# Another order of the first steps of a decoder layer: key products, biases, mask and constants

**Profile.** How to read it: one execution, slowest core, us unless ns; L and a number is a source line. 1 busy time by engine, 2 the same in 40 slices (tenths; PEclk the granted TensorE clock), 3 DMA queues, 4 the chain that set the end, 5 groups by cost and what they waited for, 6 DMA issues and landing times.

```text
span 535.2 us, 10956 instructions
## 1 busy us (share of the span) xinstructions
PE 496.5 (93%) x3286; PEld 446.6 (83%) x3286; DVE 367.2 (69%) x1088; ACT 261.7 (49%) x861; POOL 268.9 (50%) x409
## 2 busy tenths in 40 slices
PE   5888999989999899998699999999999999999981
PEld 4667888878888788998598999999999999999970
DVE  4778867857676876448976656766676666676674
ACT  3455577765767567653233444343444334444420
POOL 4553232232332432246357657775667666676564
PEclk9899999999999999999989999999999999999997
DMA  8019930645465826445265566665566666666320
GB/s 231 12 30 352 292 107 12 234 140 168 167 198 175 276 54 252 145 167 177 90 208 198 178 208 213 223 210 204 190 199 218 226 211 225 210 202 219 138 51 1
DMA packets 57536, 93.84 MB, mean 175 GB/s; under 512 B 12143, under 2 KB 49273, under 8 KB 52359
## 3 DMA queue, kind: packets, MB, share of 16 engines
q1 hardware_dynamic: 50231, 80.05, 44.4%
q0 software_dynamic: 5616, 12.82, 7.9%
q10 hardware_dynamic: 1632, 0.27, 0.3%
HBM read 65.64 MB, written 30.32 MB: 179 GB/s over the span
## 4 chain that ended last, share of the span: by engine, by line
PE 34%; POOL 19%; DVE 18%; issue 17%; DMA 5%; ACT 3%; POOLq 1%; ACTq 0%; SPq 0%; DVEq 0%
PE psum_b L1569 6%; PE psum_v L1702 5%; PE psum_a L1668 5%; POOL out L809 4%; POOL routing L805 4%; POOL work L801 3%; POOL work L796 3%; POOL front_then_w_ring L752 3%; DMA weighed_outputs<-work 2%; PE psum_m L1720 2%; DVE routing L1435 2%; PE psum_b L1818 2%; PE psum_m L1569 2%; DVE work L1451 1%; PE psum_c L1689 1%
## 5 line engine op out<-in xcount | busy, mean ns | idle before, releaser
L1024 ACT ACTIVATE front_then_w_ring<-psum_b,front_then_w_ring 128x128 f32<-128x128 f32 x160 | 45.6, 368 | 72.6 <-PE psum_b L1818 72.6
L1024 ACT ACTIVATE front_then_w_ring<-psum_a,front_then_w_ring 128x128 f32<-128x128 f32 x152 | 43.2, 368 | 72.6 <-PE psum_a L1818 72.6
L1818 PEld LDWEIGHTS psum_b<-front_then_w_ring 128*128 128x128 f32 x640 | 74.5, 192 | 0.9
L1818 PE MATMUL psum_b<-front_then_w_ring 128*128 128x128 f32 x640 | 75.1, 275 | 0.0
L1818 PEld LDWEIGHTS psum_a<-front_then_w_ring 128*128 128x128 f32 x608 | 73.2, 198 | 0.9
L1818 PE MATMUL psum_a<-front_then_w_ring 128*128 128x128 f32 x608 | 73.6, 281 | 0.0
L1841 PE MATMUL psum_v<-expert_w,front_then_w_ring 128*128 x320 | 72.6, 380 | 0.2 <-issue 0.2
L912 ACT ACTIVATE work<-psum_a,score_max 128x77 f32<-128x77 f32 x256 | 62.2, 335 | 17.6 <-DVE score_max L1193 17.4
L1841 PE MATMUL psum_c<-expert_w,front_then_w_ring 128*128 x304 | 68.9, 380 | 0.1
L1841 PEld LDWEIGHTS psum_v<-expert_w,front_then_w_ring 128*128 128x128 f32 x320 | 59.5, 191 | 7.5 <-issue 0.4
L1841 PEld LDWEIGHTS psum_c<-expert_w,front_then_w_ring 128*128 128x128 f32 x304 | 56.4, 190 | 7.2 <-issue 0.4
(11 more groups left out here) (249 smaller groups left out, 889.0 us busy)
## 6 DMA issues: line engine op xcount, KB each, us to landing
front_then_w_ring<-in_w1b SPq DMA_DIRECT2D x39, 1028.0 KB
weighed_outputs<-routing SPq DMA_DIRECT2D x16, 1024.0 KB, 6.3
expert_w<-in_w SPq DMA_DIRECT2D x8, 1024.0 KB, 10.4
weighed_outputs<-work SPq DMA_DIRECT2D x37, 128.0 KB, 2.2
token_rows<-front_then_w_ring SPq DMA_DIRECT2D x16, 128.0 KB, 1.8
token_rows<-routing SPq DMA_DIRECT2D x1, 1152.0 KB, 5.3
second_buffers<-in_x SPq DMA_DIRECT2D x4, 256.0 KB, 5.0
front_weights_then_tail<-in_b SPq DMA_DIRECT2D x1, 1024.0 KB, 8.7
```

What stands on the lines that cost most here:

```text
L1024: last = act.activation(hidT[t % 2][:, c, :], src[:, n, q * P:(q + 1) * P], ACT.Gelu, bias=bias[:, c:c + 1])
L1818: last = pe.matmul(dst[:, n, q * P:(q + 1) * P], w1[:, k, c * P:(c + 1) * P], xtT[t % 2][:, k, :], start=(k == 0), stop=(k == KD - 1))
```

**Old kernel.**

| What | Before |
| --- | --- |
| time, median of 3 runs | 536.84 us (535.76 to 541.52) |
| time of the profiled execution | 537.01 us |
| span of the profiled execution | 535.2 us |
| TensorE busy, products | 496.5 us, 93% of the span |
| VectorE busy | 367.2 us, 69% |
| ScalarE busy | 261.7 us, 49% |
| GpSimd busy | 268.9 us, 50% |
| first matmul of the scores starts | 26.22 us |
| first matmul of the loop of steps starts | 37.23 us |

**Task.**

```python
def _layernorm(x, axis=-1, eps=1e-05): ...
def attn(x, ...):                          # x is [2, 1024, 256]
    h = _layer_norm(x, gamma, beta)
    keys = h @ Wk.T + bk
    values = h @ Wv.T + bv
    key_att = keys @ Wka.T + bka
    keys_weight = jnp.exp(key_att / jnp.sqrt(256))
    keys_weight = keys_weight / jnp.cumsum(keys_weight, axis=1)
    pooled_keys = jnp.cumsum(keys_weight * keys, axis=1)
    return pooled_keys * values

def xattn(query, ctx, mask, ...):          # 16 heads of 16, ctx is [2, 77, 256]
    Q, K, V = split(query @ W_q.T), split(ctx @ W_k.T), split(ctx @ W_v.T)
    scores = jnp.where(mask, -jnp.inf, Q @ K.T / 4)
    return merge(nan_to_num(softmax(scores)) @ V) @ W_o.T

def ffn(x, ...):                           # 8 experts of width 1024, the best 2 of each token
    topk_vals, topk_idx = top_k(x @ router_w.T + router_b, 2)
    topk_w = softmax(topk_vals)
    out = x + sum over e of weight_e * (gelu(x @ w1[e].T + b1[e]) @ w2[e].T + b2[e])
    return _layernorm(out) * ln_w + ln_b

x = _layernorm(x + attn(x)); x = _layernorm(x + xattn(x, ctx)); x = _layernorm(x + ffn(x))
```

**Patch.** The second piece (tile 1) is turned and projected in a bank of psum_c instead of psum_m, and the lists of TensorE, ScalarE, VectorE and GpSimd in the prologue are put in another order to go with it. The loads of bk, bka and bv have a semaphore each. GpSimd's tables of the context's keys and the routing constants stand behind the products of pieces 0 and 1, and most of the constants are made at step 10 of the loop. The mask is multiplied on ScalarE instead of VectorE and has a semaphore of its own. The loads of x for piece 2 and of wv are issued before those of the context.

```diff
--- before.py
+++ after.py
@@ -71,6 +71,7 @@
 QUADS = HEADS // 4
 STEPS = CT * QUADS
 GROUPS = TILES // CT
+CONSTS_STEP = 10
 RANKS_STEP = (CHUNKS - 1) * STEPS + 2
 W1_ROW = KD * FF + KF
 RING3 = 3
@@ -398,7 +399,7 @@
             return (pv[:, 0:D], pc[:, 1, 0:D])[t % 2]
 
         def key_psum(p):
-            return (pm if p <= 3 else pb[:, 0, :])[:, 0:tiles_of(p) * D].rearrange("p (k n) -> p k n", k=KD)
+            return (pc[:, 1, :] if p == 1 else pm if p <= 3 else pb[:, 0, :])[:, 0:tiles_of(p) * D].rearrange("p (k n) -> p k n", k=KD)
 
         def x1_psum(p):
             return pb[:, 0, 0:tiles_of(p) * D].rearrange("p (k n) -> p k n", k=KD)
@@ -409,13 +410,13 @@
         def attention_psum(p):
             return pb[:, 1, 0:tiles_of(p) * D].rearrange("p (j d) -> p j d", d=D)
 
-        (consts_in, affine_in, wk_in, wka_in, wv_in, wq_in, late_in, k_evicted, v_evicted, v_in, zeroed, ctx_in, w2_in, b2_in, ln_in, made, mask_made, own_made,
+        (bk_in, bka_in, bv_in, affine_in, wk_in, wka_in, wv_in, wq_in, late_in, k_evicted, v_evicted, v_in, zeroed, ctx_in, w2_in, b2_in, ln_in, made, mask_in, mask_made, own_made,
          ctx_mm, kv_made, h0_ready, hT_mm, hT_ready, k_mm, kT_ready, ka_mm, kexp_ready, key_sum,
          x2_drop_made, x2_pow, ln2_drop, kk_ready, recip_ready, kw_ready, pooled_ready, v_mm, attn_ready, at_mm, sum_ready, x1_ready, x1T_mm, x1T_ready,
          q_mm, qT_ready, s_mm, max_ready, exp_ready, pT_mm, pT_ready, unit_mm, rec_ready, scale_ready,
          merged_ready, mT_mm, mT_ready, o_mm, r2_ready, x2_step, x2_var, x2_rstd_ready, x2_ready, x2T_mm, x2T_ready, lg_mm, lg_ready,
          bka_ready, carry_zero, kept, kept_pool) = (sem(n) for n in (
-             "consts_in affine_in wk_in wka_in wv_in wq_in late_in k_evicted v_evicted v_in zeroed ctx_in w2_in b2_in ln_in made mask_made own_made "
+             "bk_in bka_in bv_in affine_in wk_in wka_in wv_in wq_in late_in k_evicted v_evicted v_in zeroed ctx_in w2_in b2_in ln_in made mask_in mask_made own_made "
              "ctx_mm kv_made h0_ready hT_mm hT_ready k_mm kT_ready ka_mm kexp_ready key_sum "
              "x2_drop_made x2_pow ln2_drop kk_ready recip_ready kw_ready pooled_ready v_mm attn_ready at_mm sum_ready x1_ready x1T_mm x1T_ready "
              "q_mm qT_ready s_mm max_ready exp_ready pT_mm pT_ready unit_mm rec_ready scale_ready "
@@ -465,14 +466,14 @@
             load_x(0)
             load_weights(wka_s, wka, wka_in)
             load_x(1)
+            load_x(2)
+            load_weights(wv_s, wv, wv_in)
             load_weights(ctx_s.rearrange("p k b n -> p k (b n)"), ctxT, ctx_in)
             load_weights(wxk_s, wxk, ctx_in)
+            sp.dma_start(mask_raw, maskT).then_inc(mask_in, 16)
             load_weights(wxv_s, wxv, ctx_in)
-            load_x(2)
-            load_weights(wv_s, wv, wv_in)
+            load_weights(wq_s, wq, wq_in)
             load_x(3)
-            sp.dma_start(mask_raw, maskT).then_inc(ctx_in, 16)
-            load_weights(wq_s, wq, wq_in)
             load_x(4)
             load_weights(wo_s, wo, late_in)
             load_weights(rw_s, rw, late_in)
@@ -643,48 +644,50 @@
             input_rsqrt(0)
             input_rsqrt(1)
             block_owners()
-            input_rsqrt(2)
-            pool.wait_ge(made, MADE)
-            values_times_keys(0)
-            pool.wait_ge(k_evicted, 1)
-            keys_table(0, 0)
-            weigh_keys(0, 0)
-            input_rsqrt(3)
-            keys_table(0, 1)
-            rsqrt(LN2, 0)
-            values_times_keys(1)
-            weigh_keys(1, 0)
-            rsqrt(LN2, 1)
-            input_rsqrt(4)
-            values_times_keys(2)
             pool.memset(x2_zero, 0.0).then_inc(route_consts, 1)
             pool.memset(row0, 0.0).then_inc(route_consts, 1)
             pool.wait_ge(route_consts, 2)
             pool.memset(row0[:, :, 2], float(NOWHERE)).then_inc(route_consts, 1)
-            pool.memset(ones_f, 1.0).then_inc(route_consts, 1)
...
-            pool.tensor_copy(tri, tri_f).then_inc(route_consts, 1)
+            input_rsqrt(2)
+            pool.wait_ge(made, MADE)
+            values_times_keys(0)
+            weigh_keys(0, 0)
+            pool.wait_ge(k_evicted, 1)
+            keys_table(0, 0)
+            rsqrt(LN2, 0)
+            keys_table(0, 1)
+            values_times_keys(1)
+            weigh_keys(1, 0)
+            input_rsqrt(3)
+            rsqrt(LN2, 1)
+            input_rsqrt(4)
+            values_times_keys(2)
+            def routing_constants():
+                pool.memset(ones_f, 1.0).then_inc(route_consts, 1)
...
+                pool.tensor_copy(tri, tri_f).then_inc(route_consts, 1)
+
             def weigh(n):
                 t0, nt = SETS[n]
                 ts = slice(t0, t0 + nt)
@@ -767,6 +770,8 @@
                     input_rsqrt(piece_at("moments", H))
                 if H in (2, 4):
                     keys_table(1, H // 4)
+                if H == CONSTS_STEP:
+                    routing_constants()
                 if H == RANKS_STEP - 2:
                     weigh(0)
                 if H == RANKS_STEP + 2:
@@ -850,9 +855,9 @@
                 with nc.allow_non_contiguous_dma(reason="256 values, one per partition"):
                     act.dma_start(dst[:, :], src.rearrange("(k p) -> p k", p=P)).then_inc(affine_in, 16)
             act.dma_start(wk_s, wk.rearrange("(k p) n -> p k n", p=P)).then_inc(wk_in, 16)
-            for dst, src in ((bk_s, bk), (bka_s, bka), (bv_s, bv)):
+            for dst, src, done in ((bk_s, bk, bk_in), (bka_s, bka, bka_in), (bv_s, bv, bv_in)):
                 with nc.allow_non_contiguous_dma(reason="256 values, one per partition"):
-                    act.dma_start(dst[:, :], src.rearrange("(k p) -> p k", p=P)).then_inc(consts_in, 16)
+                    act.dma_start(dst[:, :], src.rearrange("(k p) -> p k", p=P)).then_inc(done, 16)
             def input_normalise(p):
                 act.wait_ge(LN1["rstd_ready"], p + 1)
                 if p >= 2:
@@ -986,20 +991,23 @@
             input_normalise(0)
             act.wait_ge(affine_in, 2 * 16)
             normalised(0)
-            act.wait_ge(consts_in, 3 * 16)
+            input_normalise(1)
+            act.wait_ge(bka_in, 16)
             act.mul(bka_s[:, :], bka_s[:, :], D ** -0.5).then_inc(bka_ready, 1)
-            input_normalise(1)
+            act.wait_ge(bk_in, 16)
             keys(0)
+            normalised(1)
             act.wait_ge(bka_ready, 1)
             key_weights(0)
+            keys(1)
+            input_normalise(2)
+            key_weights(1)
+            act.wait_ge(mask_in, 16)
+            act.mul(mask_b[0:SC, :], mask_raw, MASKED).then_inc(mask_made, 1)
             context_keys()
-            normalised(1)
+            normalised(2)
             context_values()
-            input_normalise(2)
-            keys(1)
-            key_weights(1)
             x1_features(0)
-            normalised(2)
             queries(0)
             keys(2)
             exponentials(0)
@@ -1384,20 +1392,18 @@
 
             for p in range(3):
                 input_moments(p)
-            dve.wait_ge(consts_in, 3 * 16)
             sum_weights(0)
             invert(0, 0)
-            dve.wait_ge(ctx_in, 4 * 16)
-            dve.tensor_scalar(mask_b[0:SC, :], mask_raw, MASKED, None, ALU.mult).then_inc(mask_made, 1)
             pool_keys(0)
+            dve.wait_ge(bv_in, 16)
             times_values(0)
+            x1_moments(0)
+            sum_weights(1)
+            x1_normalise(0)
+            invert(1, 0)
             input_moments(3)
-            x1_moments(0)
-            x1_normalise(0)
-            sum_weights(1)
-            invert(1, 0)
+            pool_keys(1)
             maximum(0)
-            pool_keys(1)
             times_values(1)
             maximum(1)
             x1_moments(1)
@@ -1545,7 +1551,7 @@
         @block.tensor
         def _(pe):
             def context_keys():
-                pe.wait_ge(ctx_in, 4 * 16)
+                pe.wait_ge(ctx_in, 3 * 16)
                 for c in range(KD):
                     for k in range(KD):
                         last = pe.matmul(pa[:, c, 0:B * SC], wxk_s[:, k, c * P:(c + 1) * P],
@@ -1580,8 +1586,8 @@
                 pe.wait_ge(h0_ready, p + 1)
                 if p >= 4:
                     pe.wait_ge(qT_ready, p - 1)
-                elif p >= 1:
-                    pe.wait_ge(kexp_ready, p)
+                elif p >= 2:
+                    pe.wait_ge(kexp_ready, (1, 3)[p - 2])
                 to_features(key_psum(p), h0(p), tiles_of(p)).then_inc(hT_mm, 1)
 
             def keys(p):
@@ -1781,17 +1787,17 @@
 
             normalised(0)
             keys(0)
+            normalised(1)
             key_weights(0)
+            keys(1)
+            values(0)
+            key_weights(1)
             context_keys()
-            normalised(1)
+            normalised(2)
+            turn_attention(0)
```

(32 more changed lines are left out.)

**Estimate beforehand.** A chain of short steps between engines bounds the first 44 us, TensorE the rest. Savings of 1.4, 1.2 and 1.5 us sum to 4.1, less 0.3: 536.84 - 3.8 gives 533.0 us, range 530.0 to 536.5.

**Effect.** The edit saved 0.5% of the run time.

| What | Before | After |
| --- | --- | --- |
| time, median of 20 runs each | 537.56 us (535.04 to 541.52) | 534.95 us (533.04 to 538.12) |
| ratio to before | | 0.995, 95% interval 0.9928 to 0.9972 |
| time of the profiled execution | 537.01 us | 536.99 us |
| span of the profiled execution | 535.2 us | 535.2 us |
| first matmul of the scores | 26.22 us | 26.14 us |

The kernel is faster by 2.6 us. The two profiled executions have the same span: the one of after is among the slower of its 20. So the profiles are read in stretches here, and the total from all the runs.

The account below looks back on a forecast made before the run.

Parts of the forecast that it names:

- The constants: 1.5 us: GpSimd's constants run from 36.10 us until the weighings start at 39.17 us; moving them returns only part, 1.5 us.
- The biases, 1.4 us: ScalarE's key bias waits on one semaphore joining three small loads; separate semaphores let keys be evicted about 9.1 us, saving 1.4.
- the table behind the weighing, 1.2 us: GpSimd's keys table of 1.22 us stands ahead of the weighing starting at 16.49 us; behind it, 1.2 us is saved.
- What TensorE won would reach the end nearly whole: After the first 44 us TensorE sets the pace, so what the start saves should reach the end nearly whole.
- The 0.3 us taken off for ScalarE: Mask and context values now stand in ScalarE's order before the first token's features; 0.3 us is taken off the saving.
- The path to a slower kernel: Context values evicted about 2.5 us later, small loads hold up values' weighing, step 10 constants delay GpSimd: about 539 us.

**Why the prediction was right, and where it was not.**

The predicted time was 533.0 us, in a range of 530.0 to 536.5 us. The kernel took 534.95 us, with 537.56 before: 2.6 us faster (1.5 to 3.9 by the interval) where 3.8 were forecast. That the time fell in the range is owed in part to the width of the range: of the 2.3 us forecast for the start of the scores (1.4 + 1.2 - 0.3), about 0.6 came.

**Main cause.** Two things make up the gain in the traces. The first is that GpSimd no longer makes its routing constants ahead of the last weighing of the third piece. From VectorE's scan of that piece to TensorE's turn of its attention the kernel took 10.63 us before and 9.07 after. It took 9.06 when only the constants were moved. In the old order it took 10.63 us with nothing changed but the semaphores of the biases, and 10.64 with TensorE kept busy. So the constants are worth 1.57 us. The second is the new order itself, worth about 0.64 us by the start of the scores, which is 26.07 us in the old order with TensorE kept busy, and 26.14 in the changed kernel, less 0.71 us of half clock. This figure is less sure, as it rests on two profiles in which TensorE's first product of the keys started at 7.71 and at 8.15 us. Together they give 2.2 us, within the measured interval.

The timed runs bear out the parts only loosely. The constants alone brought 0.7 us, and the interval (2.7 us faster to 0.6 slower) holds zero. The new order with three of the 18 constants made early, and the others back in front of the loop, brought 2.2 us (0.9 to 3.7). So the timed runs show that the order counts, and how the gain is shared out rests on the traces.

**The constants: 1.5 us.** Right, 1.57 measured. VectorE's second reciprocal was the next thing that the weighing waited for, as the prediction said, so the 3.07 us of constants (36.10 to 39.17 us) returned only in part.

**The biases, 1.4 us, and the table behind the weighing, 1.2 us.** This is the step that failed: the two were added, and little of either reached the scores.
- They overlap. The weighing waited for the later of two chains, the bias by way of the reciprocal, and the context's keys by way of the table. The 1.4 us were right for the eviction of the keys: with the bias semaphores alone it came 1.38 us sooner, counted from the start of the keys' product. But the weighing came at most 0.2 us sooner, as the table stood ahead of it. The table in turn stood in the way for 0.5 us and not 1.2, as VectorE's reciprocal ended at 15.95 us and the weighing started at 16.49. Both together move the weighing to 14.80 us, 1.69 us and not 2.6.
- The moved tables run beside other work. Two copies of two numbers, which VectorE does in 0.17 us, took 1.01 and 1.15 us, each to the end of the table (17.47 and 17.44 us, 21.77 and 21.74 us). The normalise took 0.89 us instead of 0.41 beside GpSimd's next product. All three are on the chain to the first scores, and together they took 2.3 us longer. With the tables written by ScalarE both copies took 0.17 us, the scores started at 23.96 us instead of 26.14, and the kernel took 532.39 us.

The Trainium skill, in "SBUF — State Buffer", section "SBUF: two separate sides", says that VectorE and GpSimd share one pair of ports as an exclusive lock, held for the whole instruction of the engine that started first. By the same section of the Trainium skill, an fp32 copy within SBUF is one of the instructions for which VectorE takes the pair. The two copies agree with it: each ended 0.03 us behind the table that had started before it. The normalise ended 0.16 us behind GpSimd's product (22.57 against 22.41 us), which fits less closely.

**What TensorE won would reach the end nearly whole.** Right for the loop. From the turn of that piece's attention to the first marking products of the routing it took 162.86 or 162.87 us with the constants at step 10 (the changed kernel, the constants moved alone, the tables on ScalarE). It took 162.77 to 162.86 us with them in front of the loop (three kernels; before itself took 164.48, with a stretch at half clock). So the constants at step 10 delayed nothing there. Past the loop, the single profile lost 1.2 us to a gather and more to the clock. The old order had the gather's wait too in three of its four profiles (1.47 us with only the bias semaphores changed), so it is not put down to the change.

**The 0.3 us taken off for ScalarE.** Not seen as such. The mask and the context's keys ran in stretches where ScalarE had idle time behind them (3.40 us ahead of the context's values), and the 12 small loads, which start at 20.91 us instead of 18.39, held up nothing. The path to a slower kernel that the prediction named did not open.

**What stays open.** The mean granted clock was under 0.9765 in 5 of 40 executions of the three kernels in the new order, and in 40 of 72 of those in the old one. Filling TensorE's idle time in the old order took it to 0 of 12 (9 of 17 in the kernel before beside it), but moved the time by 0.12%, with an interval from -0.37 to +0.13%. So the clock is tied to TensorE's idle time in the prologue, and whether the rarer half clock adds to the 2.2 us is not settled. The larger part of the gain is there without it: among the executions with a mean clock of 0.9765 or more, the median was 536.7 us before (12 of 31) and 534.4 after (16 of 20), 2.3 us apart. These groups were picked out after the fact. Which part of the new order brings its 0.6 us is not shown, as the second tile's own bank, the mask on ScalarE and the order of the loads had no run of their own.

**What to carry to other kernels.**

Savings on two chains that meet at one wait are not added: work out when each chain would arrive, and take the later. When an instruction of GpSimd is moved, look at what VectorE runs at its new place, down to copies of two numbers. And measure a part of a change by a distance within the trace that nothing else touches; here 1.57 us was plain in one such distance, while the whole time of the kernel moved by more than that between two executions. Look first whether TensorE's clock was the same inside both distances: with the constants back in front of the loop, 16 products inside this one took 4.57 us instead of 2.89.

**What was not expected of the hardware.**

- A VectorE copy of 128x2 numbers took 0.17 us alone and 1.15 us beside a product of GpSimd with 616 numbers per partition.
- The queries' product took 1.16 us at the full granted clock. In the changed kernel it took 1.87 us, in a stretch with a mean granted clock of 0.83, after TensorE had idled for 2.53 and 2.43 us. The same idle times do not always bring it: with the constants back in front of the loop TensorE idled for 2.52 and 2.43 us at the same places, and the same product ran at full clock (8 matmuls in 1.06 us). In the kernel before, a product of the experts' part in a like place, from 267 us, took 6.17 us for 32 matmuls that took 3.73 at 277 us, after 5.08 us of idle time.
- The first indirect gather of token rows made TensorE wait for 1.2 to 1.5 us in five of seven profiles and not at all in the two others, though it was issued 2.9 us behind the same matmul in all four profiles where that was read, two of each kind.
